# One more looked-up column on TensorE in every fourth batch, and a rearranged last stage

## The diff under test

The number of columns that TensorE looks up goes from 5, 4, 5, 4 to 5, 5, 5, 4 over four batches. Odd batches can now have a fifth column, so it has a place of its own in PSUM, in the second bank that the experts' first layer also uses; where it is computed, it comes first in its batch, and VectorE waits for both activations of that first layer before reading it. In the last stage the layer norm's scale by the standard deviation and the beta are applied to the 4 sums over heads and not to the 16 values; the index copy for the turn after next comes earlier; ScalarE weighs two experts and VectorE two (it was one and three); the input X is added before the wait for ScalarE; and the load of the experts' rows waits for the turn's output and not for its indices.

```diff
-    OWN, OWNS, L1, L2 = 5, (5, 4), 8, 16
+    OWN, OWNS, L1, L2 = 5, (5, 5, 5, 4), 8, 16
...
-        ps_fifth = ps_att[0][:, 2 * P:4 * P]
+        ps_fifth = [ps_att[m][:, 2 * P:4 * P] for m in range(2)]
...
-                for c in range(OWNS[i % 2], CH):
+                for c in range(OWNS[i % 4], CH):
                     pool.indirect_dma_start(grow[:, i % GROW, c, :], None, table,
...
-                        for c in range(OWNS[1 - s]):
+                        if s == 0 and OWNS[2 * h + 1] == OWN:
+                            own_column(1, OWN - 1)
+                        for c in range(4 if s == 0 else OWN):
                             if more:
                                 m = own_column(1 - s, c)
...
+                    if c == 4 and activated is not None:
+                        dve.wait_ge(hid_ready, activated)
...
-                    for k in range(TB):
-                        m = act.activation(gated[:, k, EX - 1, :], y_ring[:, s, k, (EX - 1) * D:EX * D], ACT.Copy,
-                                           scale=gate[:, k, EX - 1:EX])
+                    for e in range(EX - 2, EX):
+                        for k in range(TB):
+                            m = act.activation(gated[:, k, e, :], y_ring[:, s, k, e * D:(e + 1) * D], ACT.Copy,
+                                               scale=gate[:, k, e:e + 1])
                     m.then_inc(last_gated, 1)
...
+                    tail.step(V.tensor_tensor(ag, ag, over_k(gate_p[:, 1, :]), ALU.mult))
+                    tail.step(V.tensor_reduce(sc4[:, :, :], agg[:, :, :, :].rearrange("p k h e -> p k e h"), AX.X, ALU.add))
                     dve.wait_ge(tail_std, i * 2 + (s + 1))
                     tail.step(V.reciprocal(red[:, 4, :], red[:, 3, :]))
-                    tail.step(V.tensor_tensor(ag, ag, over_f(red[:, 4, :]), ALU.mult))
-                    tail.step(V.tensor_tensor(ag, ag, over_k(gate_p[:, 1, :]), ALU.mult))
-                    tail.step(V.tensor_tensor(ag, ag, over_k(gate_p[:, 2, :]), ALU.add))
-
-                    tail.step(V.tensor_reduce(sc4[:, :, :], agg[:, :, :, :].rearrange("p k h e -> p k e h"), AX.X, ALU.add))
+                    tail.step(V.tensor_tensor(sc4[:, :, :], sc4[:, :, :], over_e(red[:, 4, :]), ALU.mult))
+                    tail.step(V.tensor_tensor(sc4[:, :, :], sc4[:, :, :],
+                                              beta_sum[:, :].unsqueeze(1).broadcast_to([P, TB, EX]), ALU.add))
...
-                    for e in range(EX - 1):
+                    for e in range(EX - 2):
                         tail.mark(V.tensor_tensor(gated[:, :, e, :], y_ring[:, s, :, e * D:(e + 1) * D],
                                                 gate[:, :, e:e + 1].broadcast_to([P, TB, D]), ALU.mult))
...
+                    tail.step(V.tensor_tensor(o_half[:, 0, :, :], gated[:, :, 0, :], gated[:, :, 1, :], ALU.add))
+                    tail.step(V.tensor_tensor(o_half[:, 0, :, :], o_half[:, 0, :, :],
+                                              X[:, bass.ds(i * (2 * TB) + s * TB, TB), :], ALU.add))
                     dve.wait_ge(last_gated, i * 2 + (s + 1))
...
-                    tail.step(V.tensor_tensor(o_half[:, 0, :, :], o_half[:, 0, :, :], o_half[:, 1, :, :], ALU.add))
-                    V.tensor_tensor(o_ring[:, s, :, :], o_half[:, 0, :, :],
-                                    X[:, bass.ds(i * (2 * TB) + s * TB, TB), :], ALU.add).then_inc(out_ready, 1)
+                    V.tensor_tensor(o_ring[:, s, :, :], o_half[:, 0, :, :], o_half[:, 1, :, :], ALU.add
+                                    ).then_inc(out_ready, 1)
```

More of the change, by code:

```diff
@@ L134, in build @@
         gate_p = sb("gate_p", [P, 3, HE])
+        beta_sum = sb("beta_sum", [P, EX])
         ids = sb("ids", [P, NB], I32)
@@ L149, in build @@
         key_b = sb("key_b", [P, LANE])
-        work = sb("work", [P, 4608])
+        work = sb("work", [P, 5120])
         upper = work[:, 0:HALF]
@@ L159, in build @@
         top_half = work[:, 3712:3712 + P // 2]
-        onehot = [work[:, a:b].bitcast(BF16).rearrange("p (l e) -> p l e", l=L1)
-                  for a, b in ((0, L1 * OWNS[0] * P // 2), (L1 * OWNS[0] * P // 2, L1 * (OWNS[0] + OWNS[1]) * P // 2))]
+        onehot = work[:, :].bitcast(BF16).rearrange("p (s l e) -> p s l e", s=2, l=L1)
         shared = sb("shared", [P, 8192])
@@ L410, in build @@
         block = ctx.enter_context(nc.Block())
-        TAIL = 28
+        TAIL = 27
         class Chain:
@@ L553, in _, with code_load @@
             sp.wait_ge(code_out, 16)
-            def code_load(n, s):
-                sp.dma_start(code_row[:, s, 0:OWNS[s] * P], codes[bass.ds(n, 1), 0:OWNS[s] * P].broadcast_to([P, OWNS[s] * P])
-                             ).then_inc(code_in[s], 16)
+            def code_load(n, g):
+                width = OWNS[g % 4] * P
+                sp.dma_start(code_row[:, g % 2, 0:width], codes[bass.ds(n, 1), 0:width].broadcast_to([P, width])
+                             ).then_inc(code_in[g % 2], 16)
             for n in range(2):
@@ L561, in _ @@
             sp.wait_ge(near_ready, 1)
-            code_load(2, 0)
+            code_load(2, 2)
             rows_v = rows[0:NSLOT, :].rearrange("(p t) f -> p t f", p=P)
@@ L570, in store_rows @@
                             sp.wait_ge(near_ready, j * 4 + (g + 2))
-                            code_load(j * 4 + (g + 3), 1 - s)
+                            code_load(j * 4 + (g + 3), g + 3)
                         sp.wait_ge(orow_ready, j * 4 + (g + 2))
@@ L588, in _ @@
                 for s in range(2):
-                    sp.wait_ge(tidx_ready, i * 2 + (s + 1))
+                    sp.wait_ge(out_ready, i * 2 + (s + 1))
                     sp.dma_start(y_ring[:, s, :, :],
@@ L812, in own_column @@
                     for k in range(PIECES):
-                        m = pe.matmul(ps_own[s][:, c, :] if c < 4 else ps_fifth, onehot[s][:, l, c * P:(c + 1) * P],
+                        m = pe.matmul(ps_own[s][:, c, :] if c < 4 else ps_fifth[s], onehot[:, s, l, c * P:(c + 1) * P],
                                       piece[:, k, l, :, :].rearrange("p f l -> p (f l)"),
@@ L957, in _, with near @@
             act.activation(code_own[:, 4 * P:OWN * P], ps_att[0][:, 0:P], ACT.Copy).then_inc(code_kept, 1)
-            def near(s, landed):
+            def near(g, landed):
+                s, width = g % 2, OWNS[g % 4] * P
                 act.wait_ge(code_in[s], landed)
-                act.activation(near_code[:, s, 0:OWNS[s] * P], code_row[:, s, 0:OWNS[s] * P], ACT.Identity, bias=high_off[:, 0:1]
+                act.activation(near_code[:, s, 0:width], code_row[:, s, 0:width], ACT.Identity, bias=high_off[:, 0:1]
                                ).then_inc(near_ready, 1)
@@ L973, in per_batch @@
                             act.wait_ge(onehot_ready, n + 1)
-                            near(s, j * 32 + (h * 16 + 32))
+                            near(2 * h + s + 2, j * 32 + (h * 16 + 32))
                         act.wait_ge(expo_ready, n + 1)
@@ L1016, in _ @@
                     act.wait_ge(y_loaded[s], i * 16 + 16)
-                    for k in range(TB):
-                        m = act.activation(gated[:, k, EX - 1, :], y_ring[:, s, k, (EX - 1) * D:EX * D], ACT.Copy,
-                                           scale=gate[:, k, EX - 1:EX])
+                    for e in range(EX - 2, EX):
+                        for k in range(TB):
+                            m = act.activation(gated[:, k, e, :], y_ring[:, s, k, e * D:(e + 1) * D], ACT.Copy,
+                                               scale=gate[:, k, e:e + 1])
                     m.then_inc(last_gated, 1)
-                    act.wait_ge(out_ready, i * 2 + (s + 1))
+                    act.wait_ge(out_ready, i * 2 + (s + 3))
                     act.dma_start(out_v[:, bass.ds(i * (2 * TB) + s * TB, TB), :], o_ring[:, s, :, :]
@@ L1177, in _ @@
             pre.mark(V.memset(endT[:, NB:NB + 32], 0))
+            dve.wait_ge(ffn_in, 16 * 3)
+            pre.mark(V.tensor_reduce(beta_sum[:, :], gate_p[:, 2, :].rearrange("p (h e) -> p e h", h=HD), AX.X, ALU.add))
             for k in range(2):
@@ L1227, in _, with high_one_hots, own_lookup @@
             pre.step(V.tensor_copy(digit[:, :, 1, :], edge_dst.rearrange("p (a b) -> p a b", b=2)))
-            def high_one_hots(s, made):
+            def high_one_hots(g, made):
+                s, width = g % 2, OWNS[g % 4] * P
                 dve.wait_ge(near_ready, made)
                 for l in range(L1):
-                    m = V.tensor_scalar(onehot[s][:, l, :], near_code[:, s, 0:OWNS[s] * P], float(l), None, ALU.is_equal)
+                    m = V.tensor_scalar(onehot[:, s, l, 0:width], near_code[:, s, 0:width], float(l), None, ALU.is_equal)
                 m.then_inc(onehot_ready, 1)
-            def own_lookup(chain, n, s, g):
-                C = OWNS[s]
+            def own_lookup(chain, n, g, activated=None):
+                C, s = OWNS[g], g % 2
```

(38 more changed lines are left out.)

## What the kernel has to compute

```python
h = where(x != 0, take(W.T, x, axis=0), 0)              # 16384 tokens x 64
h = h + attention(layernorm(h))                         # blocks of 256 tokens
x = layernorm(h)                                        # input of the mixture
g = (x @ W_gat).reshape(M, HEADS, NUM_EXPERTS)          # M = 16384, 4 heads, 4 experts
src, dst = edges and self loops                         # 262144 + 16384
a_src = (g * att_src).sum(-1); a_dst = (g * att_dst).sum(-1)
e = leaky_relu(a_src[src] + a_dst[dst], 0.2)
ee = exp(e - segment_max(e, dst)[dst])
alpha = ee / (segment_sum(ee, dst)[dst] + 1e-16)
agg = segment_sum(g[src] * alpha, dst) + b_gat
scores = (layernorm(agg) * gamma + beta).mean over heads
w = softmax(top 2 scores)
out = h + sum over experts: gate[e] * (gelu(x @ W1[e] + b1[e]) @ W2[e] + b2[e])
```

## Where the time went without the edit

| | us |
|---|---|
| median of 3 runs | 2878.57 (2876.77 to 2884.37) |
| the profiled execution | 2879.3, span 2877.5 |
| TensorE busy (matmul) | 2176.2, 76% |
| VectorE busy | 2371.2, 82% |
| ScalarE busy | 874.9, 30% |
| GpSimd busy | 1893.6, 66% |
| TensorE busy from 1500 to 2000 us | 457.31 of 500 |
| VectorE busy from 1500 to 2000 us | 404.86 of 500 |
| GpSimd busy from 1500 to 2000 us | 380.43 of 500, 393 gathers |

### One profiled run, no edit

One profiled execution on the slowest core, in us unless ns is written; L12 is line 12 of the kernel. 1 busy time (PEld: TensorE's weight loads), 2 busy tenths in 40 slices (PEclk: granted clock), 3 DMA queues, 4 the chain that ended last, 5 costly groups with the idle time before them and its releaser, 6 DMA issues. The chain is left out here.

```text
span 2877.5 us, 52288 instructions
## 1 busy us (share of the span) xinstructions
PE 2176.2 (76%) x18833; PEld 1856.8 (65%) x18833; DVE 2371.2 (82%) x5863; ACT 874.9 (30%) x1557; POOL 1893.6 (66%) x1908
## 2 busy tenths in 40 slices
PE   0577776129999999999999989999999999997000
PEld 0356655128888877787777777777877787776000
DVE  9899999968888788878878887888788878877577
ACT  0355555133223222222322232223222222322222
POOL 6533331047777777777777777777777777776674
PEclk9977666559999999999999999999999999999555
DMA  2211110022222222222222222222222222221342
GB/s 78 68 28 24 28 28 13 32 59 52 54 52 64 49 52 57 57 49 52 60 53 52 53 60 50 52 57 57 50 52 57 57 49 52 60 54 38 106 135 76
DMA packets 186660, 156.69 MB, mean 54 GB/s; under 512 B 87696, under 2 KB 165440, under 8 KB 185056
## 3 DMA queue, kind: packets, MB, share of 16 engines
q1 hardware_dynamic: 109600, 113.32, 13.0%
q0 software_dynamic: 59488, 36.34, 8.4%
q10 hardware_dynamic: 17392, 4.35, 0.7%
HBM read 97.99 MB, written 55.87 MB: 53 GB/s over the span
## 5 line engine op out<-in xcount | busy, mean ns | idle before, releaser
L696 POOL DMA_INDIRECT key_b<-node_table,src_i x1600 | 1556.9, 973 | 487.9 <-issue 487.9
L813 PE MATMUL ps_sort<-piece,work 128*128 128x256 bf16 x12288 | 1410.1, 273 | 14.9 <-DVE work L1232 14.9
L813 PEld LDWEIGHTS ps_sort<-piece,work 128*128 128x128 bf16 x12288 | 1190.6, 99 | 190.9 <-issue 57.5
L976 ACT ACTIVATE ex<-expo 128x136 f32<-128x136 f32 x128 | 40.5, 316 | 1315.8 <-DVE expo L1309 1315.8
L1329 DVE TENSOR_TENSOR shared<-iota,shared 128x1024 bf16<-128x1024 bf16 x512 | 320.8, 684 | 0.0
L674 POOL DMA_INDIRECT shared<-vocabulary_rows,ids x128 | 152.5, 1191 | 237.3 <-DVE X L1149 185.8
L1232 DVE TENSOR_SCALAR work<-near_code 128x640 bf16<-128x640 bf16 (+1 forms) x1024 | 248.1, 313 | 0.0
L1294 DVE SCALAR_TENSOR_TENSOR ad_in<-key_a,key_b 128x68 f32<-128x68 f32 (+1 forms) x128 | 36.3, 283 | 243.4 <-DMA key_b<-node_table,src_i 243.3
L864 PE MATMUL ps_front<-shared 128*128 128x128 bf16 x2048 | 140.9, 220 | 101.3 <-DVE shared L1329 101.2
L864 PEld LDWEIGHTS ps_front<-shared 128*128 128x128 bf16 x2048 | 119.4, 97 | 133.9 <-DVE shared L1329 133.7
L1247 DVE TENSOR_TENSOR shared<-ps_sort,low_mask 128x512 f32<-128x512 f32 x256 | 164.9, 686 | 48.4 <-PE ps_att L813 41.0
(11 more groups left out here) (258 smaller groups left out, 2574.3 us busy)
## 6 DMA issues: line engine op xcount, KB each, us to landing
slot_rows<-orow SPq DMA_DIRECT2D x128, 204.0 KB, 1.9
key_b<-node_table,src_i POOLq DMA_INDIRECT x1600
spare<-row_codes SPq DMA_DIRECT2D x64, 320.0 KB
spare<-row_codes SPq DMA_DIRECT2D x64, 256.0 KB
expert_rows<-y_out SPq DMA_DIRECT2D x64, 256.0 KB
big<-expert_rows SPq DMA_DIRECT2D x8, 2048.0 KB, 7.8
vocabulary_rows<-big SPq DMA_DIRECT2D x4, 1088.0 KB
result<-shared ACTq DMA_DIRECT2D x8, 512.0 KB, 5.8
```

Of the source, the lines that this page charges most:

```text
L696: pool.indirect_dma_start(grow[:, i % GROW, c, :], None, table, bass.IndirectOffsetOnAxis(ap=gidx[:, i * CH + c:i * CH + c + 1], axis=0)). ...
L813: m = pe.matmul(ps_own[s][:, c, :] if c < 4 else ps_fifth, onehot[s][:, l, c * P:(c + 1) * P], piece[:, k, l, :, :].rearrange("p f l -> p ...
```

## Timing with the edit

The edit saved 1.3% of the run time.

The changed kernel takes 2840.74 us, median of 4 runs (2837.89 to 2845.77); the kernel before takes 2877.67 us beside it. The ratio is 0.9869, 95% interval 0.9854 to 0.9884: 37 us, or 1.3%, faster. The profiled execution has a span of 2839.4 us, 38.1 us under that of before.

What follows compares the result with a forecast made beforehand. GpSimd's gathers were taken to bound the kernel where the change acts. From 2878.6 us, 40.9 less for fewer gathers and 1 less for the last stage gave 2836.7; a little TensorE loss made it 2838 us, range 2828 to 2858.

Steps and rivals of the forecast that it cites:

- GpSimd's gathers bound the loop: Loop: GpSimd's gathers have only their own issue gap before them, never waiting for a buffer or index; 1600 become 1568.
- TensorE keeps up with the added column: Loop: four batches take TensorE 61.4 us against 62.6 us of GpSimd's gathers, a margin of 1.2 us.
- The contrary case: Loop: all TensorE waits stay, each extra column adds about 2.7 us, 86 us in all: 2965 us; chance of slower 0.05.
- The 1.3 us added to the sum for a loss at TensorE: Loop: a little loss from small new waits of TensorE, raising the sum from 2836.7 to 2838 us.
- 32 gathers less at 1.278 us each, 40.9 us: Loop: GpSimd does 1568 gathers for 1600 at an unchanged 1.278 us each, and all 40.9 us arrive.
- Last stage, 1 us gained: Last stage: shorter VectorE work hidden except in the last turn, gathers perhaps 0 to 5 us quicker; net 1 us gained.
- 1.2 us were foreseen: Last turn of last stage: two experts on ScalarE cost about 2 us, less some 0.8 us from shorter normalization.
- The end of the loop, 2619.8 us forecast: Loop's end: GpSimd finishes at 2660.7 - 40.9 = 2619.8 us, after TensorE alone at about 2611 us.
- a forecast gain of 41.9 us: Whole kernel: 40.9 us from fewer gathers and 1 us from the last stage, before the little loss at TensorE.

## Review

### Why the prediction held, and where two of its terms did not

The time was forecast at 2838 us, and it is 2840.7 us, 37 us less than before. The direction and the main cause are right; two terms of the sum were wrong in size, in opposite directions.

**GpSimd's gathers bound the loop, and 32 of them less are the main cause. Right.** TensorE looks up one more column in every fourth batch, so GpSimd gathers 1568 times and not 1600. Each of the 1568 gathers of after has only the engine's own issue gap before it (478.1 us in all), as each of the 1600 before had. The new lookup alone, with the old last stage put back, took 2857.9 us where the kernel before took 2892.1 us on that chip, a ratio of 0.9887: about 33 us of the 37.

**TensorE keeps up with the added column. Right, and the number too.** The forecast put four batches of TensorE at 3 x 15.71 + 14.30 = 61.4 us; in the trace after they take 61.1 us, against 63.0 us of GpSimd's gathers (49 at 1.286 us). The kernel before with a dummy column of 24 matmuls in every second batch, twice the added work, took 0.9992 (0.9982 to 1.0001) of its time. The contrary case kept all of TensorE's waits, charged 2.7 us for each added column and came to 2965 us. But already in the kernel before a fifth column made a batch only 15.71 - 14.30 = 1.4 us longer, and the waits gave way: the wait for VectorE's one-hots ahead of the histogram fell from 101.3 to 56.6 us with the change, and to 28.1 us with the dummy columns.

The 1.3 us added to the sum for a loss at TensorE show nowhere, as no gather waited for it.

**32 gathers less at 1.278 us each, 40.9 us. Mis-sized: 28.5 us in the two profiles, about 33 us (28 to 37) by the clock.** The figure by the clock is that of the new lookup alone; it is net of 1.8 us lost between the loop's gathers and those of the last stage. The step that failed took the cost of a gather as fixed. It rose from 1.278 to 1.286 us, which over 1568 gathers takes 12 us back. The median gather is 947 ns in both kernels; more gathers are long. Those that begin while VectorE makes one-hots for the histogram, instructions that both kernels have 512 times, are lengthened by 14.5 us before and 24.4 us after, of about 45 and 58 us in all. How much of that the change owns is not settled. Two more pairs of profiles, each pair from one chip, differ in the added column, though in parts of the last stage too. In them the loop's gathers took 2060.4 - 2021.8 = 38.6 us and 2043.1 - 2011.0 = 32.1 us less with it, and what gathers lost at these one-hots rose from 21.0 to 26.7 us and from 15.4 to 24.6 us. In all three pairs the mean gather is longer with the added column, by 8, 2 and 6 ns; but the kernels with the columns of before gave 972 to 983 ns among themselves, so the share of the change stays open, and so does why more gathers meet these one-hots. The explanation that TensorE's load shifts VectorE's work against the gathers found no support when TensorE alone got the work: the mean gather was 979 ns, between the other values, in a profile of the shortest of ten executions. The gathers that began in the one-hots were lengthened by 20.3 us, against 21.0 us in the kernel with the columns of before and the new last stage on the same chip, and the median time was no longer than before. With the added column cut from 24 matmuls to 3 the profiled loop stayed the same to 0.2 us and at 985 ns, though the kernel's time over four runs was 0.3% below what the new lookup and the new last stage give together. VectorE's added work for the fifth column, which may move its other instructions against the gathers, is a candidate that was not tried by itself.

**Last stage, 1 us gained. Mis-sized: 5 us by the clock, about 9 us in the traces.** The clock's figure is that of the new last stage alone, at a ratio of 0.9983 (0.9973 to 0.9993), so 2 to 8 us; why it lies under that of the traces is not shown. The step that failed said that shorter VectorE work is hidden and that fewer wide operations quicken the gathers by 0 to 5 us. The gathers from first to last took 167.4 us and not 179.4 us. Of these 12.0 us, 7.9 are shorter gathers. The other 4.1 are a shorter pause of GpSimd in the eighth and last turn, 6.13 us before and 2.03 us after, which no term had. Only 2.6 us came back behind the last gather. There 1.2 us were foreseen (ScalarE's activations at 7.9 us, measured 7.74), and from VectorE's first instruction of the last turn to the issue of the store it is 1.3 us more (18.5 before, 19.8 after); the rest lies between the last gather and that instruction. The gain needs several parts of the new last stage. With ScalarE weighing two experts and nothing else changed, gathers got 4.9 us shorter but waited 8.0 us for their indices, whose copy stood behind the wait for ScalarE, and the kernel was as fast as before (1.0001). With all the rest changed and VectorE still weighing three experts, the gathers took 176.4 us from first to last, with 12 of 128 over 1.5 us and not 1. So the fewer products shorten the gathers, and the early index copy keeps the gathers from waiting for ScalarE. What shortened the pause was not isolated; it was 6.1 to 6.2 us in the three kernels with the last stage of before unaltered and 1.9 to 2.3 us in the five others. The later load of the experts' rows is a candidate.

**The end of the loop, 2619.8 us forecast, is 2630.2 us**, by the last histogram: the longer gathers, less a start 2 us earlier. The last stage then won back most of it, so the forecast came out 3 us from the measured time because errors cancelled; that closeness is luck. Against a forecast gain of 41.9 us the spans differ by 38.1 us: 12.4 us less from the loop, 8.4 us more from the last stage, 2.0 us more ahead of the loop and 1.8 us less between the two kinds of gathers, which no term had.

### What to carry to other kernels

Where an engine runs through a stage with nothing before its instructions but its own issue gap, its count of instructions is the lever; check the next engine's slack in a stretch where that one sets the pace, here 61.1 against 63.0 us for four batches. The cost of one instruction is not fixed: it contains what other engines' instructions do to it, so give a forecast of count times cost some per cent of room. When work moves to another engine, look for anything that stands behind the wait for that engine in program order: here an index copy that feeds the pacing engine, which had to be moved ahead.

### What the runs showed of the hardware

A gather of GpSimd usually takes 0.95 us (median 947 ns in the loop), and about 2 us when a VectorE product of 128x1024 fp32 with both inputs in SBUF has begun just before it. In a turn of the changed kernel with three experts left on VectorE the products began at 2805.16 us, the gather at 2805.21, and it lasted 1.99 us; the next, begun in the third product at 2807.51, lasted 1.97 us. If the products took equal parts of 3.50 us, the first ended at 2806.33 and the third at 2808.66, and each gather ended 0.8 to 0.9 us after such an end. The same holds for the whole last stage of all eight profiles: each gather that began within a product, or within a sum of that size, ended 0.8 to 0.95 us after the end of that instruction, unless the two began at the same time to 0.01 us. What it costs so depends on how early in the product the gather begins.

The Trainium skill, "SBUF — State Buffer", section "Who interferes with whom", states that a VectorE instruction with two SBUF inputs contends with a GpSimd instruction that reads SBUF, that the port pair which the two engines share is an exclusive lock, and that the issue order decides who waits. By that rule the gather, which reads its index from SBUF, waits for the end of the product; the traces agree, with 1.99 us for 0.95. The sums that follow have two SBUF inputs as well and stretched the gathers less, by the same rule: in the changed kernel a gather begun at 2808.88 us, within the sum from 2808.08 to 2809.31 us, took 1.25 us and ended at 2810.13, again 0.8 us after the sum; the other gathers of that turn began ahead of a sum or near its end.

The same loop of gathers ran at 972, 973 and 983 ns a gather with 5 and 4 columns (979 with the dummy column) and at 978, 981, 985 and 985 ns with 5, 5, 5 and 4. Ten ns are 16 us of this kernel. The kernel before itself took 2877 us on one chip and 2892 us on another, so ratios were taken on one chip.
